# Early loads in one queue, W2 behind the first rows, and the last two tiles of layer 2 in turn

**Profiler page.** The page is one execution under the profiler, slowest core; times in us unless marked ns, Lnnn a source line. Parts: engine busy times, 40 slices in busy tenths (PEclk is TensorE's granted clock), DMA queues, the critical chain, the costliest instruction groups (busy, mean ns, idle before and its releaser), DMA issues.

```text
span 122.9 us, 1625 instructions; the slowest of 8 cores (119.2 to 122.9 us)
## 1 busy us (share of the span) xinstructions
PE 96.3 (78%) x470; PEld 76.0 (62%) x470; DVE 79.7 (65%) x219; ACT 56.8 (46%) x188; POOL 70.7 (58%) x65
## 2 busy tenths in 40 slices
PE   0000076999809997999999999879999999996793
PEld 0000075888507875798656777558888888885691
DVE  2100914365175989989897366399998799896201
ACT  0422216622643156336972734937776887730000
POOL 0078108617732879965484775693888979980000
PEclk9999999999996899999999999999999999998555
DMA  1994199500000011290000000000000000000000
GB/s 37 268 244 140 20 256 247 88 3 11 5 3 5 1 8 5 23 317 20 0 0 0 0 0 3 0 0 0 8 0 0 3 0 0 0 0 0 0 0 0
DMA packets 4423, 5.26 MB, mean 43 GB/s; under 512 B 1564, under 2 KB 2652, under 8 KB 4415
## 3 DMA queue, kind: packets, MB, share of 16 engines
q1 hardware_dynamic: 3254, 3.73, 11.5%
q10 hardware_dynamic: 521, 1.28, 3.5%
q0 software_dynamic: 640, 0.17, 2.1%
HBM read 5.17 MB, written 0.00 MB: 42 GB/s over the span
## 4 chain that ended last, share of the span: by engine, by line
PE 66%; DVE 18%; DMA 8%; issue 5%; ACT 1%; ACTq 1%; DVEq 0%
PE banks L645 14%; PE banks L641 13%; PE banks L642 12%; PE banks L601 11%; DMA w_bwd_sb<-in_w_bwd 8%; DVE acc L420 5%; PE banks L576 5%; PE banks L591 3%; PE banks L727 3%; DVE w_low L361 2%; DVE emb_apart L370 2%; DVE prod L388 2%; PE banks L654 2%; PE banks L719 2%; DVE x_low L399 1%
## 5 line engine op out<-in xcount | busy, mean ns | idle before, releaser
L335 POOL TENSOR_TENSOR part<-part,scaled 128x512 f32<-128x512 f32 (+1 forms) x34 | 44.1, 1298 | 20.2 <-ACT scaled L537 17.3
L537 ACT ACTIVATE scaled<-banks,x 128x128 f32<-128x128 f32 x133 | 37.1, 375 | 23.5 <-PE banks L645 22.6
L420 DVE SCALAR_TENSOR_TENSOR acc<-banks,x,acc 128x128 f32<-128x128 f32 x131 | 36.1, 341 | 3.9 <-PE banks L645 3.9
L641 PE MATMUL banks<-w_high,x_high 128*128 128x512 f32 (+1 forms) x80 | 32.7, 408 | 0.5 <-ACT x_high L524 0.5
L645 PE MATMUL banks<-w_high,x_low 128*128 128x512 f32 (+1 forms) x80 | 31.7, 396 | 0.8 <-DVE x_low L399 0.8
L642 PE MATMUL banks<-w_low,x_high 128*128 128x512 f32 (+1 forms) x80 | 31.5, 393 | 0.0
L313 POOL DMA_INDIRECT emb<-in_tables,rows_sb x20 | 19.7, 987 | 13.4 <-PE banks L576 5.6
L601 PE MATMUL banks<-prod,w_sb 117*128 117x256 f32 (+1 forms) x42 | 17.9, 518 | 4.6 <-DVE prod L388 4.4
L576 PE MATMUL banks<-fold_sb,emb_apart 128*40 128x16 f32 (+1 forms) x96 | 7.4, 229 | 15.7 <-DVE emb_apart L370 15.6
L641 PEld LDWEIGHTS banks<-w_high,x_high 128*128 128x128 f32 x80 | 15.3, 192 | 5.3 <-issue 1.2
L645 PEld LDWEIGHTS banks<-w_high,x_low 128*128 128x128 f32 x80 | 15.2, 190 | 4.5 <-DVE x_low L399 1.2
(11 more groups left out here) (43 smaller groups left out, 65.1 us busy)
## 6 DMA issues: line engine op xcount, KB each, us to landing
w_raw<-in_w SPq DMA_DIRECT2D x9, 256.0 KB, 4.3
wt_z_sb<-in_wt_z SPq DMA_DIRECT2D x1, 512.0 KB
wt_sb<-in_wt SPq DMA_DIRECT2D x1, 512.0 KB
w_fwd_sb<-in_w_fwd ACTq DMA_DIRECT2D x1, 409.5 KB
w_bwd_sb<-in_w_bwd ACTq DMA_DIRECT2D x1, 409.5 KB
select_raw<-in_select ACTq DMA_DIRECT2D x1, 396.5 KB
emb<-in_tables,rows_sb POOLq DMA_INDIRECT x20
w_raw<-in_w SPq DMA_DIRECT2D x1, 192.0 KB
```

Of the source, the lines that this page charges most:

```text
L335: nc.gpsimd.tensor_tensor(part[:, t, 0:width], part[:, t, 0:width], scaled[:, (n - 1) % SCALED_RING, 0:width], ALU.add).then_inc(part_adde ...
L420: nc.vector.scalar_tensor_tensor(acc[:, odd, t, :], src, scalar, b2_rep[:] if opens and k == 0 else acc[:, odd, t, :], ALU.mult, ALU.add). ...
L537: last = nc.scalar.mul(dst[:, k * S:(k + 1) * S], l2_dst(bank)[:, k * S:(k + 1) * S], x0[:, t, m:m + 1])
L641: nc.tensor.matmul(dst, x1_high[:, tile], w2_high[:, cols], start=True, stop=False)
```

**Starting point.**

| what | us |
|---|---|
| median of 3 runs (lowest, highest) | 124.83 (124.72, 124.96) |
| the profiled execution's own time | 124.65 |
| its span on the slowest core (core 5) | 122.9 |
| spans of the 8 cores | 119.2 to 122.9 |
| busy in the span: TensorE / VectorE / GpSimd / ScalarE | 96.3 / 79.7 / 70.7 / 56.8 |
| busy from 95 to 109 us: TensorE / VectorE / GpSimd / ScalarE | 14.00 / 12.59 / 12.20 / 10.71 |
| busy from 109 to 122.9 us: TensorE / VectorE | 9.94 / 5.12 |

**Task.**

```python
def _cin_layer(x0, xk, W, b):
    out = jnp.einsum('bhd,bmd,shm->bsd', xk, x0, W) + b[None, :, None]
    return jax.nn.relu(out)
x1 = _cin_layer(x0, x0, W1, b1)     # e: (512, 39, 16), S1 = S2 = 128
x2 = _cin_layer(x0, x1, W2, b2)
z = jnp.concatenate([x1.sum(axis=-1), x2.sum(axis=-1)], axis=-1)
h = jnp.concatenate([z, dense_ctx], axis=1)
h = jnp.maximum(h @ W_top1 + b_top1, 0.0)
h = jnp.maximum(h @ W_top2 + b_top2, 0.0)
y = h @ W_top3
```

**Change tried.** The five early loads go into SyncE's queue in one order (ids, `select`, `fold`, W1 forward, W1 backward), and all ten pieces of W2 wait there for the first chunk's rows. The three early low parts of W2 move on VectorE from ahead of the first embeddings to behind products 3, 4 and 5 of layer 1; the matching high parts on ScalarE move behind the first factor; ScalarE makes one small copy first. TensorE no longer waits for the first piece of W2. In the last pair, all ten banks of its first tile come ahead of the ten of its second; which banks ScalarE takes is set anew (five, then four). Each of the two tiles has its own sums and relu on VectorE, the first tile's behind the fifth bank of the second (`LAST_FIRST_AT`).

```diff
-L2_ORDER = [(pair, g, half) for pair in range(PAIRS) for g in range(GROUPS) for half in range(2)]
+L2_ORDER = [(pair, g, half) for pair in range(PAIRS - 1) for g in range(GROUPS) for half in range(2)]
+L2_ORDER += [(PAIRS - 1, g, half) for half in range(2) for g in range(GROUPS)]
-LAST_ACT = [(0, 1), (1, 0), (2, 1), (3, 0), (4, 1), (5, 0), (6, 1), (7, 0), (8, 1)]
+LAST_ACT = [(1, 0), (3, 0), (5, 0), (7, 0), (9, 0), (1, 1), (3, 1), (5, 1), (7, 1)]
+LAST_FIRST_AT = 4
 EARLY = 3
+LOADS_EARLY = 0
+W2_LOW_AT = (3, 4, 5)
...
             sp.dma_start(ids_sb[:], ids.rearrange("p (k n) -> p k n", k=2)).then_inc(ids_in, 16)
+            sp.dma_start(select_raw[:], select).then_inc(select_in, 16)
+            sp.dma_start(fold_sb[:], fold).then_inc(fold_in, 16)
+            sp.dma_start(w1_fwd_sb[:], w1_fwd).then_inc(w1_in, 16)
+            sp.dma_start(w1_bwd_sb[:], w1_bwd).then_inc(w1_in, 16)
             for n in range(GROUPS):
-                if n == EARLY:
+                if n == LOADS_EARLY:
                     sp.wait_ge(gathered[0], 16 * FH[0])
                 sp.dma_start(w2_raw[:, pieces(n)], w2[:, pieces(n)]).then_inc(w2_in[n], 16)
...
         def _(dve):
+            nc.vector.memset(zero[:], 0.0).then_inc(zero_set, 1)
             nc.vector.memset(x_split[:].bitcast(F32), 0.0).then_inc(x_cleared, 1)
...
             def finish_x2(pair):
...
-                if pair == PAIRS - 1:
-                    dve.wait_ge(part_added, len(POOL_ORDER))
-                    nc.vector.tensor_tensor(part[:, tiles, 0:2 * S], part[:, tiles, 0:2 * S], part[:, tiles, 2 * S:4 * S],
-                                            ALU.add).then_inc(part_folded, 1)
-                    dve.wait_ge(part_folded, 2 * pair + 1)
-                    nc.vector.tensor_tensor(part[:, tiles, 0:S], part[:, tiles, 0:S], part[:, tiles, S:2 * S],
-                                            ALU.add).then_inc(part_folded, 1)
...
+            def finish_last(half):
+                t, done = 2 * (PAIRS - 1) + half, 2 * (PAIRS - 1 + half)
+                dve.wait_ge(acc_added, dve_added([b for b in DVE_ORDER if b[0] == PAIRS - 1 and b[2] == half][-1]))
+                nc.vector.tensor_tensor(x2[:, t, :], acc[:, 0, t, :], acc[:, 1, t, :], ALU.add).then_inc(x2_summed, 1)
+                dve.wait_ge(part_added, pool_added([b for b in POOL_ORDER if b[0] == PAIRS - 1 and b[2] == half][-1]))
+                nc.vector.tensor_tensor(part[:, t, 0:2 * S], part[:, t, 0:2 * S], part[:, t, 2 * S:4 * S], ALU.add
+                                        ).then_inc(part_folded, 1)
+                dve.wait_ge(part_folded, done + 1)
+                nc.vector.tensor_tensor(part[:, t, 0:S], part[:, t, 0:S], part[:, t, S:2 * S], ALU.add
+                                        ).then_inc(part_folded, 1)
+                dve.wait_ge(x2_summed, done + 1)
+                dve.wait_ge(part_folded, done + 2)
+                nc.vector.tensor_tensor(x2[:, t, :], x2[:, t, :], part[:, t, 0:S], ALU.add).then_inc(x2_summed, 1)
+                dve.wait_ge(x2_summed, done + 2)
+                nc.vector.tensor_scalar(x2[:, t, :], x2[:, t, :], 0.0, None, ALU.max).then_inc(x2_ready, 1)
...
-            for n in range(EARLY):
-                w2_low_piece(n)
             set_apart(0)
             x_low_part(0)
             for j in range(L1_TILES):
                 product(0, j)
+                if j in W2_LOW_AT:
+                    w2_low_piece(W2_LOW_AT.index(j))
...
-                if half == 0:
+                if pair == PAIRS - 1 and half == 1:
+                    if g == LAST_FIRST_AT:
+                        finish_last(0)
+                    continue
+                if half == 0 and pair < PAIRS - 1:
                     continue
...
-            finish_x2(PAIRS - 1)
+            finish_last(1)
...
         def _(act):
-            act.dma_start(select_raw[:], select).then_inc(select_in, 16)
-            act.dma_start(w1_fwd_sb[:], w1_fwd).then_inc(w1_in, 16)
-            act.dma_start(w1_bwd_sb[:], w1_bwd).then_inc(w1_in, 16)
-            act.dma_start(fold_sb[:], fold).then_inc(fold_in, 16)
...
-            for n in range(EARLY):
-                w2_high_piece(n)
+            act.wait_ge(zero_set, 1)
+            nc.scalar.copy(act_first[:], zero[:])
             x_high_part(0)
             first_factor(0)
-            for n in range(EARLY, GROUPS):
+            for n in range(GROUPS):
                 w2_high_piece(n)
...
             def pool_x2(pair):
...
                 for t in (2 * pair, 2 * pair + 1):
+                    if t == T - 1:
+                        pe.wait_ge(x2_ready, PAIRS + 1)
...
-            pe.wait_ge(w2_in[0], 16)
             keep_warm(WARM[0])
...
-                if half == 0:
+                if half == (pair == PAIRS - 1):
                     continue
```

More of the change, by code:

```diff
@@ L170, in build @@
         y_sb = sb("y_sb", [1, BC])
+        zero = sb("zero", [1, 1])
+        act_first = sb("act_first", [1, 1])
         banks = ctx.enter_context(nc.psum_tensor("banks", [P, 8, BANK], F32))
@@ L192, in build @@
         apart_ready = sem("apart_ready")
+        zero_set = sem("zero_set")
         x_cleared = sem("x_cleared")
```

**After the run.** Slower: a run takes 6.0% more time than it did.

| what | before | after |
|---|---|---|
| median of 4 runs (lowest, highest), us | 124.89 (124.72, 125.39) | 132.39 (132.0, 133.04) |
| ratio to before, 95% interval | | 1.0599 (1.054 to 1.0658) |
| the profiled execution's own time, us | 124.65 | 133.04 |
| its span on the slowest core, us | 122.9 | 130.7 |
| spans of the 8 cores, us | 119.2 to 122.9 | 125.5 to 130.7 |

The change made the kernel 7.5 us slower; the forecast was 122.2 us, 2.6 us faster than the 124.8 us that its sum starts from.

What follows compares the result with a forecast made beforehand. The prediction took two stretches as touched, the opening up to TensorE's first matmul and the last pair of tiles. Its sum was 124.8 - 3.1 + 0.6 - 0.1 = 122.2 us, between 120.4 and 124.2.

Steps and rivals of the forecast that it cites:

- The opening saves 3.1 us, less 0.6 for W2 behind the first rows: Up to TensorE's first matmul: earlier ids start TensorE 3.1 us earlier; W2 competing with second gathers gives back 0.6 us.
- The end: about zero: Last pair of tiles: 0.7 and 0.4 us saved at the end, 1.0 us taken back for VectorE, about zero net.
- Five operations of about 0.3 us inside the pair cost VectorE about 1.0 us: Last pair: busy VectorE gets five more operations and meets the third pair's sum earlier, 1.0 us taken back.
- Narrower sums at the end and half of the pooling earlier: 1.1 us: Kernel's end: final sums on one tile save about 0.7 us; half the pooling matmuls running earlier saves 0.4 us.
- The strongest way to the other side: Late W2 and b1 stall layer 2, VectorE ends the last pair 1.5 us later: 125.8 us; slower side's chance 0.13.

**Why the prediction was wrong.**

The main cause of the loss is the new order of the last pair: with the changed opening and the old order the kernel took 123.15 us, with the changed opening and the new order 132.39, so the order costs 9.2 us where "about zero net" was forecast. The code for the third pair is placed by the group count of the last pair. When its two tiles run one behind the other instead of in turn, a group is one bank and no longer two, and the third pair's work comes after half as many banks.

- *The opening saves 3.1 us, less 0.6 for W2 behind the first rows.* The mechanism was right: TensorE's first matmul came 2.87 us earlier on the slowest cores, 3.2 us in the medians of all eight. The price of W2 was too small. The second chunk's rows landed 3.5 us after their last issue instead of 1.5, because all of W2 was on its way beside them, and the net gain was 1.7 us (124.87 to 123.15) instead of 2.5. With three W2 pieces sent ahead of the first rows the lag moved to the first rows, and the time was no better (123.64 us). The Trainium skill, "DMA: Bandwidth & Descriptors", section "Issuing engines are not separate DMA queues", says that DMAs issued by ScalarE, SyncE or GpSimd run on the same 16 DMA engines and interleave; the two lags of 3.5 and 3.9 us agree.
- *The end: about zero.* This is the step that failed. Its first omission is TensorE. The prediction counted the third pair's sum coming earlier on VectorE, but not that TensorE's pooling of that pair comes earlier too, behind 7 banks instead of 14, and then waits in order for the sum. It stood 2.89 us and then, on the slowest core, ran at a granted clock of 0.50 (1.2 GHz) for 6.7 us. The wait was the same on all eight cores, but on two of them the clock stayed at 1.00, and there the last pair with its pooling took 2.9 us less than on the slowest (25.4 against 28.3), against 19.5 in the old order. So most of the loss is there at full clock, and the slow stretch adds up to 2.9 us on the cores that set the time. Moving the pooling back behind 14 banks alone gave 129.04 us; moving VectorE's sum back behind 6 banks as well, which cut TensorE's remaining wait for a free bank from 2.0 to 0.8 us, gave 126.79 us. Together 5.6 of the 9.2 us.
- *Five operations of about 0.3 us inside the pair cost VectorE about 1.0 us.* The size was wrong, for about 0.3 us is what such an operation takes when GpSimd has nothing to do. Beside GpSimd's adds of 1.3 to 1.5 us the five took 4.2 us, single ones 1.26 and 1.30 us instead of 0.29. The kernel before showed this already: its relu of 128x256 numbers took 1.27 us for the third pair, beside GpSimd, and 0.29 us at the end. Putting the five behind the last bank gave 2.3 us with the third pair's pooling and sum already moved back (126.79 to 124.48), and 3.2 us with all else as changed (132.39 to 129.16). The Trainium skill, "SBUF — State Buffer", section "Who interferes with whom", says that a VectorE instruction with two SBUF inputs contends with a GpSimd instruction that reads SBUF; the trace agrees, 0.29 against 1.26 us for the same 128x128 addition.
- *Narrower sums at the end and half of the pooling earlier: 1.1 us.* From VectorE's last bank to the copy of the pooled sums the changed kernel took 2.6 us (119.24 to 121.85) where it was 3.7 (110.25 to 113.92). That size was right, but in part by luck: the five final operations of VectorE came out 0.8 us shorter (2.5 to 1.6 us) where 0.7 was forecast, while all four pooling matmuls still ran at the end, behind matmuls of the MLP that had waited 2.9 us for VectorE's last reads.
- *The strongest way to the other side.* It named late W2 and VectorE 1.5 us later, 125.8 us. The side was right, the way was not: late W2 did not make the opening slower than before, VectorE's part was too small, and TensorE's wait was not in it.

1.3 us between the new order with the third pair's pooling and sum and the first tile's sums all moved back (124.48) and the old order with the same opening (123.15) are not explained.

**What to carry to other kernels.**

When the order of a loop changes, look for everything on every engine that is placed by its counter, and check that what it waits for comes as early as it does now. Take an operation's duration from a stretch with the same neighbours: an addition of VectorE in SBUF took 0.29 us alone and 1.26 us beside GpSimd. And a stall of TensorE may cost more than its length: the slow stretch behind it fell on six of eight cores, and the slowest core sets the time.

**What the runs showed of the hardware that was not expected.**

The same wait had different prices on different cores. In the changed kernel TensorE was busy throughout before it waited 2.88 to 2.90 us on all eight cores; behind the wait four cores ran nearly 7 us at half the clock, two about half as long, and two at 1.00 throughout. With the pooling moved back, a wait of 2.0 us was followed by 3.5 us at 0.51 on one core and by a clock of 1.00 on seven; with a longest bank wait of 0.8 us in the last pair the clock stayed at 1.00 on all eight. What decides between the cores was not isolated. The Trainium skill, "TensorE: Matmul & The Clock Gate", section "What's actually happening", describes such a gate: the default state is throttled and activity releases it; the traces agree in the two levels, 0.50 and 1.00.

VectorE's relu of 128x128 numbers, which has one tensor as input, was slowed too: 1.30 us beside GpSimd's adds in the kernel with the third pair's pooling and sum moved back, 0.23 us with GpSimd done.
